# A gated delta-rule layer on one core: the values are turned one projection later in the filling, and the block inverse is eliminated in five shares a step

## The chip, the cores and the metric

One Trainium2 chip, one core of it. The metric is the time of one execution in device microseconds; lower is better.

## What is computed

The input is 4 sequences of 512 tokens and 256 features, layer-normalised to `xn`. Its attention part projects `xn` to queries, keys and values of 16 heads of 128, sends them through a causal convolution of four taps and a silu, normalises queries and keys, and runs the gated delta rule over the tokens of every head:

```python
def step(S, inp):
    q_t, k_t, v_t, g_t, b_t = inp
    S = S * jnp.exp(g_t)[..., None, None]
    kv_mem = jnp.einsum('bhk,bhkv->bhv', k_t, S)
    delta = (v_t - kv_mem) * b_t[..., None]
    S = S + jnp.einsum('bhk,bhv->bhkv', k_t, delta)
    o_t = jnp.einsum('bhk,bhkv->bhv', q_t, S)
    return (S, o_t)
...
o = o * jax.nn.silu(z)
var = jnp.mean(o * o, axis=-1, keepdims=True)
o = o * lax.rsqrt(var + EPS) * norm_weight
return o.reshape(Bs, Ts, VAL_DIM) @ W_out
```

A mixture-of-experts part makes a gate `g` from the same `xn`; the result is `x + s * g` with `s` the attention output.

## The kernel before, in words

A first block (`front`) computes the norm, the decays and the gate. The second (`mixer`) is what the change touches. Its work is 64 heads (4 sequences of 16), each with 512 tokens in 4 chunks of 128. The recurrence over tokens is replaced by one over chunks: a head's masked key products give a triangular matrix per chunk, which is inverted, and then four small steps of `solve`, `outputs` and `state` carry the 128 x 128 state from chunk to chunk.

Every engine runs its own loop `for t in range(LAST)` (L915 for TensorE, L1128 for ScalarE, L1319 for VectorE, L1415 for GpSimd, L706 for SyncE's DMAs), whose order is written by hand; semaphores join them. In step `t`, head `a1 = t - 1` is projected and convolved, `a2 = t - 2` is transposed and its grams are masked, `up = t - 15` has its inverse completed by doubling (`level` 0 to 3), `hc = t - 16` goes through its four chunks, and older heads are normed and written. So steps 1 to 15 only fill (`t < DEPTH`), steps 16 to 64 do everything, and the later ones drain.

On TensorE `project(a, j)` (L760) makes six matmuls of 128x512 for keys, queries or values into one of two banks; a bank is free when the convolution before the last is done. `turn_k`, `turn_q` and `turn_v` transpose keys, queries and values into one bank `B_t`, which `grams` (L791) uses as well. `turn_v` (L801, the rows of line L777 with `mix_vt`) has to wait until VectorE has read the last grams from that bank (`masked`, L1240); `turn_k` waits until ScalarE has copied the turned values out (`values`, L1076), and `turn_q` until it has copied the keys (`keys`, L1062). ScalarE also takes the first tap of each projection (`tap0`, L1039); VectorE adds the other three (`conv`, L1222).

In a full step VectorE takes the first state (`state(hc, 0)`, a copy, L1260), for which TensorE's product L898 must be there; TensorE's `state_in` (L874) multiplies the keys with that state, VectorE forms the residual from it (`residual`, L1250), TensorE's `solve` (L887) applies the inverse, ScalarE copies the result (`delta`, L1108), and `outputs` (L898, L902) gives the next state's product (`state`, L1264) and the output. L843 is `level` 0 of the doubling, which stands on TensorE just ahead of `state_in`. L798 is `grams`.

The diagonal blocks of 32 of the triangular matrices are inverted on VectorE, all 128 blocks of 8 heads (a group) together, column by column (`invert`, L1295): each column is a product (L1308) and a subtraction (L1310) over all partitions, with up to 256 elements; two instructions that fill the start stand ahead of the first column, and a transposed copy (L1317) behind the last. `COLUMNS` (L567) cuts the 31 columns of a group into 16 shares, and `eliminate(c)` (L1322) is called at four places of each step. Group `g` begins in step `8 g + 10` at place 1 and takes 16 places, that is until place 0 four steps on; in the other steps nothing is eliminated. Place 0 stands ahead of the key convolution in a filling step, and ahead of `state(hc, 0)` in a full one. SyncE then stores the inverse and its transpose and loads them where the doubling needs them (`blocks_out`, `blocks_back`, `first_levels`).

Of the kernel before, what the change touches and what calls it, by code (L numbers as in the profile page):

```python
# [16 lines left out]
GH = 8  # L17
# [3 lines left out]
BL = 32  # L21
# [544 lines left out]

COLUMNS = (0, 1, 4, 5, 9, 10, 11, 12, 15, 16, 17, 19, 22, 22, 24, 26, BL - 1)  # L567

# [5 lines left out]
def mixer(nc, ctx, T, D, PS):  # L574
# [54 lines left out]
    with nc.Block() as block:  # L629
# [129 lines left out]
        def _(pe):  # L759
# [155 lines left out]
            for t in range(LAST):  # L915
                a1, a2, up, hc, yh = t - 1, t - 2, t - DEPTH + 1, t - DEPTH, t - DEPTH - 2
                if t < DEPTH:
                    if live(a1):
                        project(a1, KEY)
                    if live(a2):  # L920
                        turn_k(a2)
                        turn_q(a2)
# [14 lines left out]
                    if live(up):  # L937
                        level(up, 3, None)
                    if live(a2):
                        turn_v(a2)  # L940
                    continue

                if live(hc):
                    solve(hc, 0)
# [267 lines left out]
        def _(dve):  # L1212
# [106 lines left out]
            for t in range(LAST):  # L1319
                a1, a2, hc, yq, yh = t - 1, t - 2, t - DEPTH, t - DEPTH - 1, t - DEPTH - 2  # L1320

                def eliminate(c):  # L1322
                    g, k = divmod(4 * t + c - 41, 4 * GH)
                    if 0 <= g < GROUPS and k < len(COLUMNS) - 1:
                        invert(g, k)

                if t < DEPTH:
                    eliminate(0)
                    if live(a1):
                        conv(a1, KEY, (1, 2, 3))  # L1330
                    if live(a2):
                        factors(a2)
                    eliminate(1)
                    if live(a1):
                        conv(a1, QRY, (1, 2, 3))
                    if live(a2):
                        masked(a2, 0)
                        masked(a2, 1)
                    eliminate(2)
                    if live(a1):  # L1340
                        conv(a1, VAL, (1, 2, 3))
                    if live(a2):
                        masked(a2, 2)
                        masked(a2, 3)
                    eliminate(3)
                    continue
# [6 lines left out]
                if live(hc):  # L1353
                    state(hc, 0)

                if live(hc):
                    residual(hc, 1)
                if live(a2):
                    factors(a2)
                if live(a1):  # L1360
                    conv(a1, KEY, (1, 2))
                eliminate(1)
                if live(hc):
# [9 lines left out]
                if live(a1):  # L1373
                    conv(a1, QRY, (1, 2))
                eliminate(2)
                if live(hc):
# [9 lines left out]
                if live(a1):  # L1386
                    conv(a1, VAL, (1, 2, 3))
                eliminate(3)
                if live(hc):
# [123 lines left out]
```

## Time and profile before

| what | value |
|---|---|
| median of 2 runs | 1854.14 us (1853.86 to 1854.43) |
| the profiled execution's own time | 1860.65 us |
| its span, first to last instruction | 1858.9 us |
| TensorE matmul busy | 1572.5 us, 85% |
| VectorE busy | 1187.6 us, 64% |
| ScalarE busy | 963.3 us, 52% |
| GpSimd busy | 675.9 us, 36% |
| mean granted TensorE clock | 0.923 |

A row of the timeline has the start in us from the span's begin, the length, engine, line, operation, the tiles written and read, shapes and a count of merged instructions; in brackets stands how long the engine sat idle before it and what ended that. PE is TensorE, DVE VectorE, ACT ScalarE, POOL GpSimd. The granted clock is a share of 2.4 GHz: 1.0 or 0.5 at any moment.

### The profile page before, as it was taken

Reading aid. Unit: us, or ns where it says so; the run is one execution under the profiler, and the core shown is the slowest. Engines: PE = TensorE matmul, PEld = TensorE weight load, DVE = VectorE, ACT = ScalarE, POOL = GpSimd, SP = SyncE. Lnnn points to the kernel's source line nnn. Section 1 sums busy time; section 2 is a strip of 40 time slices with the busy share of each in tenths; the row PEclk is TensorE's granted clock in tenths of the full one; section 3 lists DMA queues with packets and bytes.
Section 4 is the critical chain, followed back from the end, with each engine's and each line's share of the span. In section 5 each row is a group of like instructions: output and inputs, shape, how many; then the busy total and the mean of one; then the engine's idle time right before and its main releaser. Section 6 shows DMA issues by size and latency. Waiting matters only on the chain.

```text
span 1858.9 us, 34079 instructions
## 1 busy us (share of the span) xinstructions
PE 1572.5 (85%) x11488; PEld 1312.0 (71%) x11488; DVE 1187.6 (64%) x2464; ACT 963.3 (52%) x3139; POOL 675.9 (36%) x615
## 2 busy tenths in 40 slices
PE   4589999666665799899899899889999988988987
PEld 4367887544444578787788778778778877876775
DVE  6555555354468479768867976886797698545222
ACT  2332222244343566576666667667666766733442
POOL 0354232333233344444453444344443443411111
PEclk9989999876677799899999999999999999977999
DMA  3254444433343565666586585567567655644331
GB/s 122 77 164 137 147 133 142 142 105 105 111 141 119 180 221 173 213 217 184 176 253 185 179 253 179 188 205 221 182 206 224 205 194 178 191 129 153 93 118 46
DMA packets 257116, 306.25 MB, mean 165 GB/s; under 512 B 116272, under 2 KB 200880, under 8 KB 240560
## 3 DMA queue, kind: packets, MB, share of 16 engines
q1 hardware_dynamic: 256944, 304.08, 52.4%
q8 instruction: 93, 1.52, 0.3%
q14 instruction: 79, 0.65, 0.1%
HBM read 188.41 MB, written 115.61 MB: 164 GB/s over the span
## 4 chain that ended last, share of the span: by engine, by line
PE 41%; DVE 24%; ACT 8%; issue 7%; POOL 0%; DMA 0%; ACTq 0%; DVEq 0%; POOLq 0%
PE bank L771 10%; DVE mix_acc L1222 8%; DVE mix_xt L1310 5%; PE bank L911 5%; DVE mix_tmp L1308 5%; PE bank L798 4%; PE bank L777 4%; PE bank L827 3%; ACT mix_jk L1016 3%; PE bank L874 3%; PE bank L887 3%; DVE mix_big L1240 2%; PE bank L862 2%; PE bank L892 2%; DVE mix_r L1250 1%
## 5 line engine op out<-in xcount | busy, mean ns | idle before, releaser
L1222 DVE SCALAR_TENSOR_TENSOR mix_acc<-bank,mix_cw,mix_acc 128x511 f32<-128x511 f32 (+2 forms) x576 | 429.3, 745 | 107.1 <-ACT mix_acc L1039 96.7
L1039 ACT ACTIVATE mix_acc<-bank,mix_cw 128x512 f32<-128x512 f32 x192 | 131.7, 686 | 153.8 <-PE bank L771 143.8
L771 PE MATMUL bank<-mix_xh,mix_wl 128*128 128x512 f32 x384 | 188.5, 491 | 19.3 <-POOL mix_wl L1430 15.1
L1440 POOL TENSOR_TENSOR mix_rs<-mix_rs,mix_half 128x4 f32<-128x4 f32 x64 | 67.1, 1048 | 347.7 <-DVE mix_rs L1279 347.7
L798 PE MATMUL bank<-mix_big 128*128 128x256 f32 x512 | 151.0, 422 | 26.3 <-ACTq L1072 26.3
L1436 POOL TENSOR_TENSOR mix_big<-mix_big,mix_cb 128x512 f32<-128x512 f32 x64 | 81.2, 1269 | 251.8 <-PE bank L798 251.8
L771 PE MATMUL bank<-mix_xh,mix_wh 128*128 128x512 f32 x384 | 169.9, 442 | 0.0
L771 PE MATMUL bank<-mix_xl,mix_wh 128*128 128x512 f32 x384 | 168.2, 438 | 0.0
L911 PE MATMUL bank<-mix_wo,mix_yt 128*128 128x256 f32 x512 | 156.6, 411 | 1.4 <-ACT mix_yt L1125 1.4
L1108 ACT ACTIVATE mix_dl<-bank 128x128 f32<-128x128 f32 x256 | 70.9, 277 | 166.5 <-PE bank L887 165.5
L874 PE MATMUL bank<-mix_st,mix_big 128*128 128x128 f32 x384 | 90.7, 319 | 64.7 <-DVE mix_st L1260 53.5
L1250 DVE SCALAR_TENSOR_TENSOR mix_r<-bank,ncum,mix_ld 128x128 f32<-128x128 f32 x192 | 66.5, 346 | 114.8 <-PE bank L874 114.8
L1421 POOL TENSOR_TENSOR mix_kk<-mix_kk,mix_half 128x4 f32<-128x4 f32 x64 | 64.7, 1010 | 198.4 <-DVE mix_be L1234 198.4
L798 PEld LDWEIGHTS bank<-mix_big 128*128 128x128 f32 x512 | 100.1, 215 | 47.2 <-ACTq L1072 35.7
L228 POOL TENSOR_TENSOR moe_hl<-moe_h,moe_hh 128x512 fp32r<-128x512 f32 x56 | 75.9, 1357 | 155.0 <-ACT moe_hh L158 155.0
L1264 DVE SCALAR_TENSOR_TENSOR mix_st<-mix_st,gc,bank 128x128 f32<-128x128 f32 x128 | 44.5, 348 | 136.2 <-PE bank L898 135.2
L827 PE MATMUL bank<-mix_wz,mix_xb 128*128 128x128 f32 x1024 | 126.5, 277 | 0.0
L1430 POOL TENSOR_TENSOR mix_wl<-mix_w,mix_wh 128x768 fp32r<-128x768 f32 x64 | 119.6, 1870 | 6.4 <-ACT mix_wh L1032 6.4
L827 PEld LDWEIGHTS bank<-mix_wz,mix_xb 128*128 128x128 f32 x1024 | 121.5, 195 | 0.0
L1310 DVE TENSOR_TENSOR mix_xt<-mix_xt,mix_tmp 128x31 f32<-128x31 f32 (+15 forms) x248 | 115.0, 464 | 8.5
L874 PEld LDWEIGHTS bank<-mix_st,mix_big 128*128 128x128 f32 x384 | 64.3, 196 | 79.0 <-DVE mix_st L1260 57.2
L186 DVE TENSOR_TENSOR moe_h<-bank,moe_sg 128x512 f32<-128x512 f32 x56 | 38.7, 691 | 125.3 <-issue 54.3
(175 smaller groups left out, 4193.0 us busy)
## 6 DMA issues: line engine op xcount, KB each, us to landing
spill_scratch<-mix_big SPq DMA_DIRECT2D x64, 1024.0 KB, 4.8
mix_ld<-spill_scratch SPq DMA_DIRECT2D x64, 1024.0 KB, 6.2
mix_w<-in_W_heads SPq DMA_DIRECT2D x64, 384.0 KB, 5.3
moe_eb<-eg_rows_scratch SPq DMA_DIRECT2D x64, 256.0 KB, 3.7
decay_scratch<-moe_e SPq DMA_DIRECT2D x64, 256.0 KB, 2.1
mix_e<-decay_scratch SPq DMA_DIRECT2D x64, 256.0 KB, 2.9
mix_cb<-cum_rows_scratch SPq DMA_DIRECT2D x64, 256.0 KB, 3.7
masked_scratch<-mix_big SPq DMA_DIRECT2D x64, 256.0 KB, 2.4
```

What stands on the lines that cost most here:

```text
L771: last = nc.tensor.matmul(PJ[m % 2][:], w[:, a % 2, k, j, :], v[:, x, k, :], start=(i == 0), stop=(i == len(parts) - 1))
L798: nc.tensor.matmul(B_t[:, 256 * (c % 2):256 * (c % 2) + 256], BIG[:, k, chunk(c)], BIG[:, k:q + 1:q - k, chunk(c)], start=True, stop=True) ...
L827: last = nc.tensor.matmul(B_l[:, chunk(c)], xb[:, k, chunk(c)], WZ[:, n % 2, k, :], start=(k == 0), stop=(k == KT_ - 1))
L874: nc.tensor.matmul(B_c[:, chunk(1)], key(n)[:, chunk(c)], ST[:, c % 2], start=True, stop=True).then_inc(S["ks"], 1)
L911: nc.tensor.matmul(B_y[c // 2][:, DM * (c % 2):DM * (c % 2) + DM], YT[:, n % 2, chunk(c)], WO[:, n % 3, :], start=(h == 0 and c % 2 == 0), ...
L1039: nc.scalar.activation(ACC[:, j], PJ[m % 2][:], ACT.Copy, scale=CW[:, a % 4, NTAP * j + 3:NTAP * j + 4]).then_inc(S["t0"], 1)
L1222: nc.vector.scalar_tensor_tensor(out=ACC[:, j, i:NTOK], in0=PJ[m % 2][:, 0:NTOK - i], scalar=CW[:, a % 4, NTAP * j + 3 - i:NTAP * j + 4 - ...
L1250: nc.vector.scalar_tensor_tensor(out=R[:], in0=B_c[:, chunk(1)], scalar=ncum[:, u:u + 1], in1=LD[:, n % 2, VV, chunk(c)], op0=ALU.mult, op ...
L1308: link(nc.vector.tensor_tensor(prod, bc(NB[:, j:j + 1, j + 1:BL], [P, j + 1, m]), bc(XT[:, 0:j + 1, j:j + 1], [P, j + 1, m]), ALU.mult))
L1310: ins = nc.vector.tensor_tensor(XT[:, 0:j + 1, j + 1:BL], XT[:, 0:j + 1, j + 1:BL], prod, ALU.subtract)
L1430: nc.gpsimd.tensor_tensor(WL[:, t % 2], W[:, t % 2], WH[:, t % 2].bitcast(FP32), ALU.subtract).then_inc(S["wl"], 1)
L1436: nc.gpsimd.tensor_tensor(g, g, CB[:, a2 % 2], ALU.mult).then_inc(S["qg"], 1)
```

## The change

`turn_v` of a filling step moves from the end of step `t` to step `t + 1`, behind the projection of that step's keys; in step 16 it comes first, where it stood before in time. The elimination gets five places a step instead of four and `COLUMNS` 20 shares instead of 16.

```diff
-COLUMNS = (0, 1, 4, 5, 9, 10, 11, 12, 15, 16, 17, 19, 22, 22, 24, 26, BL - 1)
+COLUMNS = (0, 1, 4, 5, 7, 9, 10, 11, 12, 13, 15, 16, 17, 19, 20, 22, 22, 24, 26, 27,
+           BL - 1)
...
                 if t < DEPTH:
                     if live(a1):
                         project(a1, KEY)
+                    if live(t - 3):
+                        turn_v(t - 3)
                     if live(a2):
                         turn_k(a2)
                         turn_q(a2)
...
                     if live(up):
                         level(up, 3, None)
-                    if live(a2):
-                        turn_v(a2)
                     continue
 
+                if t == DEPTH:
+                    turn_v(t - 3)
                 if live(hc):
                     solve(hc, 0)
...
                 def eliminate(c):
-                    g, k = divmod(4 * t + c - 41, 4 * GH)
+                    g, k = divmod(5 * t + c - 52, 5 * GH)
                     if 0 <= g < GROUPS and k < len(COLUMNS) - 1:
                         invert(g, k)
...
                     eliminate(0)
                     if live(a1):
                         conv(a1, KEY, (1, 2, 3))
+                    eliminate(1)
                     if live(a2):
                         factors(a2)
-                    eliminate(1)
+                    eliminate(2)
...
                 if live(hc):
                     state(hc, 0)
 
+                eliminate(1)
                 if live(hc):
                     residual(hc, 1)
                 if live(a2):
                     factors(a2)
                 if live(a1):
                     conv(a1, KEY, (1, 2))
-                eliminate(1)
+                eliminate(2)
```

The later places 2 and 3 become 3 and 4, at the same spots. With the new numbers the shares of every place but 0 keep their columns and their spots; only the shares of place 0 are cut: columns 5 to 8 into 5, 6 and 7, 8; 12 to 14 into 12 and 13, 14; 19 to 21 into 19 and 20, 21; 26 to 30 into 26 and 27 to 30. Group 0 falls into filling steps 10 to 14, groups 1 to 6 into full steps, group 7 into steps 66 to 70 of the drain.

On TensorE, in the filling, at the end of step 6 and the begin of step 7 (`mix_vt` holds the values of head 4, `mix_big` the keys and queries, `mix_xh`, `mix_xl` the tokens' parts and `mix_wh`, `mix_wl` the weights'), before:

```order
L771 MATMUL bank<-mix_xh,mix_wh 128x512
L798 MATMUL bank<-mix_big 128x256 x2
L777 MATMUL bank<-ident,mix_vt 128x128 x4
L771 MATMUL bank<-mix_xh,mix_wl 128x512
L771 MATMUL bank<-mix_xl,mix_wh 128x512
L771 MATMUL bank<-mix_xh,mix_wh 128x512
L771 MATMUL bank<-mix_xh,mix_wl 128x512
L771 MATMUL bank<-mix_xl,mix_wh 128x512
L771 MATMUL bank<-mix_xh,mix_wh 128x512
L777 MATMUL bank<-ident,mix_big 128x128 x8
```

And at the same place with the change (line numbers are one higher here):

```order
L772 MATMUL bank<-mix_xh,mix_wh 128x512
L799 MATMUL bank<-mix_big 128x256 x2
L772 MATMUL bank<-mix_xh,mix_wl 128x512
L772 MATMUL bank<-mix_xl,mix_wh 128x512
L772 MATMUL bank<-mix_xh,mix_wh 128x512
L772 MATMUL bank<-mix_xh,mix_wl 128x512
L772 MATMUL bank<-mix_xl,mix_wh 128x512
L772 MATMUL bank<-mix_xh,mix_wh 128x512
L778 MATMUL bank<-ident,mix_vt 128x128 x4
L778 MATMUL bank<-ident,mix_big 128x128 x8
```

The four transposes of the values have moved behind the six matmuls of the next keys and now stand next to the turns of keys and queries.

On VectorE, at the begin of full step 29 (`mix_nb` holds the blocks, `mix_xt` their inverse, `mix_st` the state, `mix_r` the residual), before:

```order
L1284 TENSOR_SCALAR mix_wo<-mix_wo,nw 128x256
L1308 TENSOR_TENSOR mix_tmp<-mix_nb,mix_xt 128x240
L1310 TENSOR_TENSOR mix_xt<-mix_xt,mix_tmp 128x20x12
L1308 TENSOR_TENSOR mix_tmp<-mix_nb,mix_xt 128x231
L1310 TENSOR_TENSOR mix_xt<-mix_xt,mix_tmp 128x21x11
L1308 TENSOR_TENSOR mix_tmp<-mix_nb,mix_xt 128x220
L1310 TENSOR_TENSOR mix_xt<-mix_xt,mix_tmp 128x22x10
L1260 COPY mix_st<-bank 128x128
L1250 SCALAR_TENSOR_TENSOR mix_r<-bank,ncum,mix_ld 128x128
```

And with the change (line numbers three higher):

```order
L1287 TENSOR_SCALAR mix_wo<-mix_wo,nw 128x256
L1311 TENSOR_TENSOR mix_tmp<-mix_nb,mix_xt 128x240
L1313 TENSOR_TENSOR mix_xt<-mix_xt,mix_tmp 128x20x12
L1263 COPY mix_st<-bank 128x128
L1311 TENSOR_TENSOR mix_tmp<-mix_nb,mix_xt 128x231
L1313 TENSOR_TENSOR mix_xt<-mix_xt,mix_tmp 128x21x11
L1311 TENSOR_TENSOR mix_tmp<-mix_nb,mix_xt 128x220
L1313 TENSOR_TENSOR mix_xt<-mix_xt,mix_tmp 128x22x10
L1253 SCALAR_TENSOR_TENSOR mix_r<-bank,ncum,mix_ld 128x128
```

The copy of the first state has moved ahead of the last two of the three columns; the residual follows behind them.

## Rows read from the trace of the kernel before

**Rows 1.** Windows: filling, main steps; busy by engine, then clock, DMA.

```profile
368.40:647.66 279.26, 183.11 (x636) 130.75 (x637) 159.62 (x313) 117.42 (x370) 93.18 (x87) 0.71 0.42 126
647.66:1603.26 955.60, 879.13 (x7468) 760.05 (x7466) 737.82 (x1652) 641.99 (x2203) 414.42 (x387) 0.98 0.64 202
```

**Rows 2.** Waits of the whole span: us in total, times, longest.

```profile
PE bank L874 <- DVE mix_st L1260: 53.5, 32, 3.0
PE bank L777 <- DVE mix_big L1240: 39.7, 16, 4.9
```

**Rows 3.** Timeline of the filling around the turn of the fifth head's values.

```profile
463.09 1.76 PE L798 MATMUL bank<-mix_big 128*128 128x256 f32 x4
...
466.29 0.87 DVE L1240 SCALAR_TENSOR_TENSOR mix_big<-bank,mix_bb,mix_e 128x256 f32<-128x256 f32 x2
...
467.30 0.63 PE L777 MATMUL bank<-ident,mix_vt 128*128 128x128 f32 x4 [2.44 <-DVE mix_big L1240]
...
467.69 0.51 PE L771 MATMUL bank<-mix_xh,mix_wl 128*128 128x512 f32 x1
...
469.71 0.63 PE L771 MATMUL bank<-mix_xh,mix_wh 128*128 128x512 f32 x1
...
470.96 0.59 ACT L1076 ACTIVATE mix_big<-bank 128x512 f32<-128x512 f32 x1
```

**Rows 4.** Timeline: the first and the last of the 13, masked end and copy.

```profile
389.18 0.86 DVE L1240 SCALAR_TENSOR_TENSOR mix_big<-bank,mix_bb,mix_e 128x256 f32<-128x256 f32 x2
...
394.08 0.59 ACT L1076 ACTIVATE mix_big<-bank 128x512 f32<-128x512 f32 x1
...
618.24 0.86 DVE L1240 SCALAR_TENSOR_TENSOR mix_big<-bank,mix_bb,mix_e 128x256 f32<-128x256 f32 x2
...
623.52 0.59 ACT L1076 ACTIVATE mix_big<-bank 128x512 f32<-128x512 f32 x1
```

**Rows 5.** Windows, VectorE alone: third filling step with elimination; all four.

```profile
583.42:601.15 17.73, 15.33 (x32) 0.81 0.47 156
...
sum 73.22, DVE 59.33; mean DVE 14.83
```

**Rows 6.** Timeline of VectorE in a main step without elimination.

```profile
842.63 0.29 DVE L1260 COPY mix_st<-bank 128x128 f32<-128x128 f32 x1 [1.76 <-PE bank L898]
...
845.47 0.35 DVE L1250 SCALAR_TENSOR_TENSOR mix_r<-bank,ncum,mix_ld 128x128 f32<-128x128 f32 x1 [2.55 <-PE bank L874]
```

**Rows 7.** Timeline of main step 29, third of its group's four.

```profile
903.06 0.40 DVE L1308 TENSOR_TENSOR mix_tmp<-mix_nb,mix_xt 128x240 f32<-128x240 f32 x1
...
903.50 0.41 DVE L1310 TENSOR_TENSOR mix_xt<-mix_xt,mix_tmp 128x240 f32<-128x240 f32 x1
...
905.20 1.19 POOL L1412 TENSOR_TENSOR mix_big<-mix_big,mix_kk 128x512 f32<-128x512 f32 x1
...
905.53 1.11 DVE L1308 TENSOR_TENSOR mix_tmp<-mix_nb,mix_xt 128x220 f32<-128x220 f32 x1
...
907.09 0.29 DVE L1260 COPY mix_st<-bank 128x128 f32<-128x128 f32 x1
...
907.44 0.49 PE L874 MATMUL bank<-mix_st,mix_big 128*128 128x128 f32 x2 [1.83 <-DVE mix_st L1260]
...
907.97 0.35 DVE L1250 SCALAR_TENSOR_TENSOR mix_r<-bank,ncum,mix_ld 128x128 f32<-128x128 f32 x1 [0.58 <-PE bank L874]
...
909.87 0.63 PE L887 MATMUL bank<-mix_r,mix_big 128*128 128x128 f32 x2
...
912.95 0.35 DVE L1264 SCALAR_TENSOR_TENSOR mix_st<-mix_st,gc,bank 128x128 f32<-128x128 f32 x1 [2.50 <-PE bank L898]
```

**Rows 8.** Windows: main step 29, and step 32 without elimination; columns as in rows 1.

```profile
903.60:925.29 21.69, 19.52 (x159) 16.86 (x158) 17.85 (x42) 13.41 (x47) 8.90 (x9) 0.92 0.58 191
...
965.65:983.82 18.17, 17.84 (x160) 15.61 (x158) 11.40 (x26) 13.34 (x47) 8.40 (x9) 1.00 0.60 199
```

**Rows 9.** Timeline of main step 30, fourth of its group: the second state.

```profile
934.13 0.35 DVE L1264 SCALAR_TENSOR_TENSOR mix_st<-mix_st,gc,bank 128x128 f32<-128x128 f32 x1 [0.89 <-PE bank L898]
```

More of the change, by code:

```diff
@@ L1338, in _ @@
                         masked(a2, 1)
-                    eliminate(2)
+                    eliminate(3)
                     if live(a1):
@@ L1344, in _ @@
                         masked(a2, 3)
-                    eliminate(3)
+                    eliminate(4)
                     continue
@@ L1374, in _ @@
                     conv(a1, QRY, (1, 2))
-                eliminate(2)
+                eliminate(3)
                 if live(hc):
@@ L1387, in _ @@
                     conv(a1, VAL, (1, 2, 3))
-                eliminate(3)
+                eliminate(4)
                 if live(hc):
```

## The prediction

> **What bounds the kernel now.** I read the profile by stages first. The program falls into a front part, 15 filling steps (368 to 648 us), 49 main steps that still project (648 to 1603 us) and a tail behind them [rows 1]. In the filling TensorE is busy for 183 of 279 us and its granted clock is 0.71 of 2.4 GHz on average; in the main steps it is busy for 879 of 956 us at 0.98. So the filling is a chain of waits, the main part is nearly full. The view of waits then names two that this change is about: TensorE waits for VectorE's last masked product before it turns the values (39.7 us, 16 times), and for the first state of a head before `state_in` (53.5 us, 32 times) [rows 2].
>
> The timeline of one filling step shows the first [rows 3]. The grams end at 464.85. VectorE ends the masked products at 467.16. TensorE turns the values at 467.30, and only behind that come the six matmuls of the next keys, 467.69 to 470.34, and ScalarE's copy of the turned values at 470.96. The turn of the keys waits for that copy (one bank serves all turns), and the rest of the step hangs on it. From masked end to copy: 3.80 us. The reader should see that TensorE stood idle for 2.44 us while the next projection was free to run.
>
> The timeline of VectorE in a main step without elimination shows two holes: 1.76 us before the first state, 2.55 us between that state and the first residual [rows 6]. In a step with elimination the column products stand in front of the state: TensorE waits 1.83 us for it, the hole behind shrinks to 0.58, and the second state waits again, 2.50 us [rows 7]. The other steps of this kind repeat the pattern.
>
> **Filling: the turn moved behind the next key projection.** 13 turns move (heads 0 to 12); the fourteenth stands where it stood. No instruction is added, and ScalarE, GpSimd and SyncE keep their order. The stretch from masked end to the copy was, in the order of the heads, 4.04, 3.54, 2.79, 3.84, 3.80, 3.72, 3.60, 2.79, then four with elimination beside them (4.00, 4.25, 3.98, 4.28), then 4.42 (whole for the fifth, ends for the first and the last of the 13: [rows 3, 4]). Behind the change it is the 0.14 us to the turn, the turn itself (0.63, or 1.09 at the lower clock) and the step to ScalarE: 0.9 us. The nine without elimination sum to 32.5, less 9 x 0.9: 24.4 us. The moved projection starts at the grams' end. It has the 2.31 us to the masked end for 2.65 us of work at the lower clock, so part of it can stick out: I take off 0.3 in each of nine, leaving 21.7. What hides it is VectorE's last convolution and masked products; were that cover gone, its 2.65 us would return, 13 times.
>
> In the four steps with elimination VectorE may become the end. Over them it is busy 59.3 of 73.2 us, so 13.9 us are to be had in all; the third has only 2.40 [rows 5]. The chain alone would give 16.5 less 4 x 0.9, 12.9 us. I hold each step to VectorE's idle time less 0.5: the third then gives 1.9 instead of 3.1, and the others lose 0.2 together, which leaves 11.5. From that I take 1, because the inverse of the first group now ends behind the key convolution while the step that needs it comes sooner. Filling: 21.7 + 10.5 = 32 us. Bounds: 21 us, if each of nine gains only 1.9 (the shortest stretch, 2.79 less 0.9) and the four gain 1; 59 us, if in addition the clock rose. At 1.0 the 183 us of TensorE work at 0.71 would shrink by 53; half of that, 27, is what I let a chain of waits give back.
>
> **Main steps: the front share split in two.** A group of eight heads is eliminated over four steps and a bit. Only one share in each of four steps changes: before, three to five columns in front of the first state (with the copy of the inverse in the last of them); now one or two columns in front, the rest behind it. Every other share keeps its place and columns. The work is the same, so VectorE gains only what it idled. In the step shown the first pair of products takes 0.85 us (903.06 to 903.91) [rows 7]; the state can then run and TensorE finds it in time. The rest follows and the residual comes straight behind it, its product long done. So the 0.58 us are filled, and I count 0.55 a step. What is late next differs. In the first two steps of a group a further share stands behind the residual, so VectorE stays the bound and 0.55 is all. In the third and fourth none does: there the second state still waited 0.89 us (2.50 where the clock fell) [rows 7, 9]. Now `solve` can follow the residual at once, instead of behind the delayed query projection (909.87, 1.55 us after the residual's end), and I leave 0.15 of the wait: 0.55 + 0.74 = 1.29. A group: 2 x 0.55 + 2 x 1.29 = 3.7; six groups: 22 us.
>
> The step shown has a granted clock of 0.92 against 1.00 in a plain step [rows 8]: behind TensorE's 1.83 us of waiting a stretch ran at 1.2 GHz. Its price is 2.50 - 0.89 = 1.6 us. Seven of the 24 steps show such a drop behind this wait in the same view; one stands here. TensorE now waits less there but still some, ahead of `solve`; I credit half, 5.6 us. Main: 22 + 5.6 = 28 us. Bounds: 13 (24 x 0.55) and 34 (all seven drops gone). The inverse is copied about 0.3 us later (the state's 0.29 stands in front); SyncE reaches its store later than that, so I cost it at nothing. If SyncE came to wait, level 0 of the next head would stall in front of `state_in`.
>
> A page bears on the shares' own length. Of the column products one takes 0.40 us, another of nearly the same size 1.11 [rows 7]. The Trainium skill (GPSIMD Engine Reference, Key points) says that GpSimd shares its SBUF interfaces with VectorE, with contention for instructions of two SBUF inputs, as these are. The trace agrees: a GpSimd product of 1.19 us had begun 0.33 us ahead of the long one [rows 7]. By that rule a share that meets one more GpSimd instruction loses about 0.7 us, 20 us over 28 steps, and the time would be 1812; the shares move by one copy of 0.29 us, so I take nothing.
>
> **Tail.** Group 7 has four such steps too. No projection hides anything there, so I count the 0.55 alone, 4 x 0.55 = 2 us; between nothing, if the chain waits elsewhere, and 6, if each step also lost a drop of 1.6.
>
> **Sum.** 32 + 28 + 2 = 62 us off the profiled execution's 1860.65 (span 1858.9 and 1.75 around it): 1798.7. The median of the runs is 6.5 us below that execution, so 1792.
>
> **Rivals.**
>
> Rival 1: VectorE sets the end in every elimination step. For it: 2.40 us of spare time in the tightest filling step [rows 5]. Against it: the waits of 0.89 and 2.50 in the third and fourth steps. Then the filling gives 21.7 + 4, the main part 13: 39 us, 1815.
>
> Rival 2: The wait only moves. `solve` waits for the residual as long as TensorE waited for the state, and the drops of the clock stay. For it: the residual still stands behind the same products. Against it: the query projection now runs meanwhile. The filling alone remains: 32 us, 1822.
>
> Rival 3: The clock rises in the filling. TensorE's longest wait of a step goes and projection, grams and projection follow each other. For it: the clock is at 1.0 in the main steps, where waits are short [rows 1, 8]. Against it: the turns of keys and queries still wait for ScalarE's copies inside each filling step. Then 59 + 34 + 4 = 97 us, 1757. The Trainium skill (TensorE: Matmul & The Clock Gate, Part 1, What's actually happening) holds that the throttled clock is the default and activity releases it; the 0.71 and 0.98 agree with it, and by it this rival gains.
>
> Rival 4: Slower: the clock falls. TensorE's waits become fewer but longer, ahead of `solve` and behind the turn of the values, and each leaves a stretch at 1.2 GHz. In the filling at 0.5 throughout, 183 x 0.71 / 0.5 = 260 us of work, 77 more, half of it on the chain: 38. In the 17 elimination steps that have no drop now, 1.6 each: 27. Against the 56 us without the credit that is 9 us slower: 1863. It decides from a mean clock under about 0.55 in the filling together with 0.92 in every elimination step. Against it: the summed waits shrink in both places.
>
> **Numbers.** Forecast 0.60, rival 1 0.14, rival 2 0.07, rival 3 0.15, rival 4 0.04. Two per cent of 1854, 37 us, is about what a measurement of this kernel can tell from no change: the line lies at 1817. Forecast, rival 3 and half of rival 1 lie beyond it: 0.82 faster. Rivals 2 and 4 and the rest of 1 are within, less 0.02 for a deeper fall of the clock: 0.16 same, 0.02 slower. The range runs from rival 3 to rival 2: 1760 to 1822.
>
> **What would show it.** Right: TensorE's wait for the masked products before the turn nearly gone from the view of waits, the copy of the values about 0.9 us (up to 1.5) behind the masked end, filling steps shorter by 2.5 to 3 us, the masked ends of the third elimination step 15.8 instead of 17.73 us apart, plain main steps still at 18.17 [rows 8]; `state_in`'s wait for the first state gone in 24 steps, the residual with no wait before it, a shorter wait at `solve` in its place; elimination steps shorter by 0.5 in the first two of a group and by 1.2 to 2.9 in the last two. Wrong: filling steps shorter by under 1.5 us, a wait of TensorE for the residual as long as the old one, a filling clock under 0.65, or plain main steps that change.

## The result and the profile after

The changed kernel takes 1767.50 us (median of 2 runs, 1765.94 to 1769.06) against 1854.14 before: a ratio of 0.9533 with a 95% interval of 0.9492 to 0.9574, so 4.7% faster. I had forecast 1792 in a range of 1760 to 1822, with rival 3 (the clock rises) at 1757: sign and range hold, and the time lies nearer to rival 3 than to the forecast. The profiled execution took 1765.94 us, 94.7 less than that of before, where my sum had 62.

I cut both executions at the same four marks: the end of the first head's masked products, and the end of `gated` (the last instruction of a full step's chain) in steps 16, 64 and 70. So the tail here is steps 65 to 70. Windows of before: filling, main, tail. The columns are start and end, length in us, busy time and count of PE, PEld, DVE, ACT and POOL, granted clock, DMA share, GB/s:

```profile
390.05:662.60 272.55, 183.23 (x706) 131.94 (x707) 154.78 (x310) 116.27 (x373) 92.44 (x87) 0.71 0.46 138
662.60:1618.95 956.35, 880.41 (x7478) 761.87 (x7477) 737.91 (x1654) 643.01 (x2210) 412.30 (x385) 0.98 0.64 201
1618.95:1727.04 108.09, 90.50 (x728) 77.62 (x727) 49.40 (x138) 37.93 (x145) 18.54 (x18) 0.78 0.44 132
```

The same windows of after:

```profile
389.08:613.79 224.71, 157.16 (x700) 116.33 (x701) 154.96 (x310) 117.26 (x372) 92.78 (x87) 0.83 0.54 168
613.79:1535.44 921.65, 869.80 (x7479) 751.32 (x7478) 734.51 (x1655) 642.76 (x2210) 410.81 (x385) 0.99 0.66 209
1535.44:1632.49 97.05, 80.00 (x728) 69.02 (x727) 48.17 (x137) 37.98 (x145) 18.23 (x18) 0.88 0.49 147
```

The filling gave 47.8 us (32 forecast), the main steps 34.7 (28), the tail 11.0 (2). The remaining 1.2 us lie ahead of the first mark and behind the last. VectorE, ScalarE and GpSimd are nearly as busy as before in each stretch. TensorE's busy time in the filling fell from 183 to 157 us, though the kernel has no matmul less (the six of the window that are missing are a key projection that now ends ahead of the first mark): the products ran at a mean clock of 0.83 in place of 0.71.

The timeline of the filling after the change, around the turn of the sixth head's values, one head on from [rows 3]:

```profile
459.64 0.59 PE L799 MATMUL bank<-mix_big 128*128 128x256 f32 x2
...
460.09 0.50 PE L772 MATMUL bank<-mix_xh,mix_wl 128*128 128x512 f32 x1
...
461.35 0.40 PE L772 MATMUL bank<-mix_xh,mix_wh 128*128 128x512 f32 x1
...
462.36 0.86 DVE L1243 SCALAR_TENSOR_TENSOR mix_big<-bank,mix_bb,mix_e 128x256 f32<-128x256 f32 x2
...
463.37 0.63 PE L778 MATMUL bank<-ident,mix_vt 128*128 128x128 f32 x4 [1.62 <-DVE mix_big L1243]
...
464.04 0.60 ACT L1079 ACTIVATE mix_big<-bank 128x512 f32<-128x512 f32 x1 [1.56 <-PE bank L778]
```

The six products of the next keys are over at 461.75, 1.5 us ahead of the masked end at 463.22; the copy of the values begins 0.82 us behind that end, where it was 3.80. In all 13 steps it is 0.81 or 0.82. A product of 128x512 now takes 0.39 to 0.40 us here, against 0.63 in [rows 3]: this stretch runs at the upper of the two clock levels (granted clock 1.00 from 459 to 465 us).

In the view of waits the wait for the first state, 53.5 us in [rows 2], is down to 3.8 us in 5 waits, and `solve` waits for the residual in its place (13.8 us, 31 times before). The wait ahead of the turns is halved, from 39.7 us; it did not nearly go, as the prediction had it, because the six products are over before VectorE is:

```profile
PE bank L888 <- DVE mix_r L1253: 30.7, 43, 3.0
...
PE bank L778 <- DVE mix_big L1243: 19.3, 16, 2.2
...
PE bank L875 <- DVE mix_st L1263: 3.8, 5, 2.4
```

### The profile page after: what moved, and what is told of

It is laid out like the page before. It is cut to its first block, busy times and chain, and to the rows that moved or that the text cites. A ratio compares the mean times of both kernels' runs of the same rounds, so it can differ in the third digit from the quotient of the medians.

```text
span 1764.1 us, 34083 instructions
## 1 busy us (share of the span) xinstructions
PE 1528.2 (87%) x11488; PEld 1278.9 (72%) x11488; DVE 1183.4 (67%) x2464; ACT 965.1 (55%) x3139; POOL 674.7 (38%) x615
## 4 chain that ended last, share of the span: by engine, by line
PE 38%; DVE 25%; ACT 7%; issue 6%; DMA 2%; SPq 1%; POOL 1%; ACTq 0%; DVEq 0%; POOLq 0%
DVE mix_acc L1225 9%; PE bank L772 7%; PE bank L912 5%; DVE mix_xt L1313 5%; DVE mix_tmp L1311 5%; PE bank L828 4%; PE bank L799 3%; PE bank L778 3%; PE bank L888 3%; ACT mix_jk L1019 3%; PE bank L875 2%; DVE mix_big L1243 2%; PE bank L863 2%; PE bank L893 2%; DVE mix_r L1253 2%
## 5 line engine op out<-in xcount | busy, mean ns | idle before, releaser
L772 PE MATMUL bank<-mix_xh,mix_wl 128*128 128x512 f32 x384 | 183.1, 477 | 19.4 <-POOL mix_wl L1435 14.1
L799 PE MATMUL bank<-mix_big 128*128 128x256 f32 x512 | 141.1, 400 | 30.2 <-ACTq L1075 26.4
L772 PE MATMUL bank<-mix_xh,mix_wh 128*128 128x512 f32 x384 | 161.7, 421 | 0.0
L772 PE MATMUL bank<-mix_xl,mix_wh 128*128 128x512 f32 x384 | 161.0, 419 | 0.0
L912 PE MATMUL bank<-mix_wo,mix_yt 128*128 128x256 f32 x512 | 152.9, 403 | 1.4 <-ACT mix_yt L1128 1.4
L799 PEld LDWEIGHTS bank<-mix_big 128*128 128x128 f32 x512 | 92.9, 200 | 48.9 <-ACTq L1075 34.1
L169 ACT ACTIVATE moe_sg<-bank 128x512 f32<-128x512 f32 x56 | 33.3, 595 | 158.4 <-PE bank L238 158.4
L1311 DVE TENSOR_TENSOR mix_tmp<-mix_nb,mix_xt 128x31 f32<-128x31 f32 (+15 forms) x248 | 113.6, 458 | 5.3 <-DMA mix_nb<-masked_scratch 1.6
```

The source lines that it names most:

```text
L772: last = nc.tensor.matmul(PJ[m % 2][:], w[:, a % 2, k, j, :], v[:, x, k, :], start=(i == 0), stop=(i == len(parts) - 1))
L799: nc.tensor.matmul(B_t[:, 256 * (c % 2):256 * (c % 2) + 256], BIG[:, k, chunk(c)], BIG[:, k:q + 1:q - k, chunk(c)], start=True, stop=True) ...
L912: nc.tensor.matmul(B_y[c // 2][:, DM * (c % 2):DM * (c % 2) + DM], YT[:, n % 2, chunk(c)], WO[:, n % 3, :], start=(h == 0 and c % 2 == 0), ...
L1311: link(nc.vector.tensor_tensor(prod, bc(NB[:, j:j + 1, j + 1:BL], [P, j + 1, m]), bc(XT[:, 0:j + 1, j:j + 1], [P, j + 1, m]), ALU.mult))
```

## The experiments

Every run stood beside runs of the kernel before on its own chip (medians 1855 to 1859 us); ratios are to those. The stretches are read from windows at the three marks, in each run's profiled execution.

| run | median us | ratio, 95% interval | filling | main | tail |
|---|---|---|---|---|---|
| before | 1854.14 | | 272.5 | 956.4 | 108.1 |
| after | 1767.50 | 0.9533, 0.9492 to 0.9574 | 224.7 | 921.6 | 97.1 |
| turn alone | 1814.19 | 0.9757, 0.9726 to 0.9788 | 227.8 | 955.2 | 102.7 |
| split alone | 1807.45 | 0.9727, 0.9692 to 0.9763 | 271.0 | 924.9 | 94.5 |
| before, turn's wait filled | 1827.29 | 0.9833, 0.9791 to 0.9876 | 243.7 | 960.2 | 102.9 |
| before, trimmed products | 1823.16 | 0.9811, 0.9761 to 0.9862 | 239.7 | 958.9 | 102.7 |
| before, products in main | 1839.08 | 0.9916, 0.9886 to 0.9946 | 271.2 | 948.6 | 97.8 |
| after, share all behind | 1800.84 | 0.9682, 0.9644 to 0.9720 | 227.8 | 941.0 | 110.6 |
| after, 13 products | 1763.70 | 0.9513, 0.9483 to 0.9543 | 223.5 | 924.3 | 93.3 |
| after, trimmed products | 1752.06 | 0.9430, 0.9376 to 0.9484 | 212.6 | 921.7 | 93.1 |
| after, early fills | 1761.70 | 0.9502, 0.9474 to 0.9531 | 228.2 | 911.5 | 95.6 |
| both, 13 products | 1750.33 | 0.9439, 0.9414 to 0.9464 | 223.6 | 908.5 | 98.1 |
| both, trimmed | 1743.15 | 0.9370, 0.9316 to 0.9423 | 209.9 | 912.4 | 95.6 |

**Do the two parts add?** The turn alone, on the kernel before:

```diff
                         project(a1, KEY)
+                    if live(t - 3):
+                        turn_v(t - 3)
...
-                    if live(a2):
-                        turn_v(a2)
```

> Only the turn of the values moves; the elimination keeps its four places. Theory: the filling's gain belongs to the turn and the main part's and drain's to the split, and they add up. Then the filling is about 46 us shorter than before (a little less than with both, since the front shares of group 0 still stand before the key convolution), the copy of the values follows the masked end by 0.8 us, the granted clock of the filling rises from 0.70 to about 0.82, the main steps stay as before: some 1808 us. Rival: the turn alone gives only the 32 us of the chain and the clock rose because of the split: about 1822 us.

And the split of the shares alone, which is the rest of the change:

> Only the elimination changes; the turn of the values stands at the end of the filling step. Theory: main part 35 us shorter, drain 11 us shorter, filling nearly unchanged (0 to 3 us): some 1807 us, and no wait of state_in for the first state in the full steps. Rival: part of the main part's gain came from the other phase in which the clock's stretches fell after a shorter filling; then the drops of the clock in the third and fourth steps of a group are still there in several groups and the gain is 25 us or less: 1820 us and above.

The turn gave 44.7 us in the filling and 1.2 in the main steps, the split 31.5 in the main steps and 1.5 in the filling. Each part acts in its own stretch, and the two ratios multiply to 0.949, just below the lower end of the change's own interval. With the split alone the third and fourth steps of every group ran at a clock of 1.00, as in all seven runs that have the split of the change; in the four with the order of before and nothing added there, six to eight of the twelve ran at 0.92 or below.

**Is the filling's surplus the clock?** On the kernel before, eight products that nobody reads fill TensorE's wait ahead of each turn; the chain of waits stays:

```diff
+                        for _ in range(8):
+                            nc.tensor.matmul(B_y[0][:, 0:DM], ident[:], ident4[:, 0:DM], start=True, stop=True)
                         turn_v(a2)
```

> The kernel before with eight added matmuls of 128x256 on constants ahead of each turn of the values in the filling; their product is written to a bank that is not in use yet and not read. They take about 1.7 us at the higher clock and lie in TensorE's wait of 2.2 to 3 us for the masked products. If the filling's gain beyond the 32 us was the clock alone, which rises because TensorE has no long wait left there, the clock of the filling rises here too and the filling becomes 10 to 16 us shorter without any change of the chain. Rival: the clock follows from the shorter step, not from the wait; then it stays near 0.70 and the time is the same or up to 10 us longer.

The filling's window in that run:

```profile
388.90:632.60 243.70, 186.24 (x916) 145.17 (x915) 156.77 (x311) 116.40 (x373) 92.56 (x87) 0.92 0.51 155
```

More work on TensorE, nothing taken away, and 28.8 us less: nearly twice the upper end of what I expected. The clock went from 0.71 to 0.92.

**Chain and clock apart.** First the changed kernel with 13 such products a step, in the waits that are left:

```diff
                         turn_v(t - 3)
+                        busy(3)
...
                         turn_k(a2)
+                        busy(3)
...
                         project(a1, QRY)
+                    if live(a2):
+                        busy(7)
```

`busy(k)` makes k of them.

> The changed kernel; in each filling step of TensorE 13 extra products of 128x256 whose results nobody reads stand where it still waits: 3 behind the turn of the values, 3 behind the turn of the keys, 7 behind the query projection. The chain of waits is that of the changed kernel. Theory (gain of the turn = a shorter chain plus a clock that rose by itself, and part of the clock is still to be had): mean granted clock of the filling from 0.83 to over 0.90, filling from 225 us to 208 to 216, the time 1751 to 1759. Against the kernel before with its own extra products (244 us at 0.92) that leaves about 30 us for the chain alone at an equal clock, near the 32 forecast. Rival (all of the 48 us are chain, and the clock no longer counts): filling 223 to 228 whatever the clock, the time 1766 to 1771. Main steps the same in both.

The clock came to 0.98, yet the filling stayed at 223.5 us as the rival said. But the rival was not shown by that: the first eight masked ends stood 14.75 or 14.76 us apart, all seven times, with the copy of the keys 2.54 us behind them instead of 2.22. The products themselves stood in the way. So I cut them to 2, 2 and 4 and left them out of steps 10 to 14, where VectorE eliminates:

> The changed kernel with fewer extra products, 2 behind the turn of the values, 2 behind the turn of the keys and 4 behind the query projection, and none in steps 10 to 14 where VectorE eliminates; nobody reads them. Theory A (the 13 of the earlier run stood in the way: they held the turn of the keys back by 0.3 us and the first grams by about 1 us; without that a clock near 1.0 still shortens the chain): the free filling steps 13.6 to 14.1 us apart instead of 14.3 to 16.6, filling 212 to 218 us, the time 1754 to 1761. Theory B (the free steps of the changed kernel are held by ScalarE and VectorE, and TensorE's clock no longer counts): steps 14.6 to 15.2, filling 222 to 226, the time 1764 to 1769.

The kernel before got nearly the same products (3 ahead of the turn of the values, 2 behind that of the keys, 4 behind the query projection):

> The kernel before with nearly the same extra products in the same waits as in the trimmed run of the changed kernel (3 ahead of the turn of the values, 2 behind the turn of the keys, 4 behind the query projection, none in steps 10 to 14; nobody reads them). With the clock high in both, the difference of the two is the shorter chain alone. If it is what I worked out for the chain in free steps at full clock (masked end to copy 2.8 us before, 0.8 after: 2 us a step), the free steps are 2 us apart, nine of them 18 us, and the filling is 234 to 246 us, the time 1818 to 1828. If the clock was the whole gain, the free steps are as long as in the changed kernel with its extra products, within 0.5 us.

Four windows now tell the two causes apart. Each holds the first seven filling steps, from one masked end to the one seven steps on. Before:

```profile
390.05:527.38 137.33, 91.20 (x266) 64.15 (x266) 63.44 (x119) 54.17 (x175) 44.38 (x42) 0.64 0.38 114
```

After:

```profile
389.08:495.53 106.45, 72.22 (x266) 53.23 (x266) 62.70 (x120) 55.01 (x175) 44.72 (x42) 0.82 0.47 148
```

Before with the trimmed products:

```profile
388.81:495.09 106.28, 82.96 (x392) 64.18 (x392) 63.16 (x119) 54.26 (x175) 44.66 (x42) 1.00 0.49 148
```

After with the trimmed products:

```profile
389.29:481.75 92.46, 80.10 (x378) 60.95 (x378) 62.50 (x120) 55.03 (x175) 44.83 (x42) 1.00 0.54 170
```

Divided by seven, a step takes 19.62 and 15.21 us, and with the clock at 1.00 in both 15.18 and 13.21. So the shorter chain is worth 1.97 us a step at the upper level, and the change's 4.41 holds another 2.44 that are the clock's. The chain's size can be read off the rows. In the run of before with the trimmed products, masked end (448.67 + 0.87) to copy is 2.79 us:

```profile
448.67 0.87 DVE L1248 SCALAR_TENSOR_TENSOR mix_big<-bank,mix_bb,mix_e 128x256 f32<-128x256 f32 x2
...
452.33 0.59 ACT L1084 ACTIVATE mix_big<-bank 128x512 f32<-128x512 f32 x1
```

and in that of after with them 0.81:

```profile
441.27 0.86 DVE L1252 SCALAR_TENSOR_TENSOR mix_big<-bank,mix_bb,mix_e 128x256 f32<-128x256 f32 x2
...
442.94 0.60 ACT L1088 ACTIVATE mix_big<-bank 128x512 f32<-128x512 f32 x1 [1.59 <-PE bank L778]
```

2.79 less 0.81 is 1.98, the difference of the steps. The theory of the trimmed run held: steps of 13.21, below the 13.6 to 14.1 expected, a filling of 212.6, and a time 2 us below the range given. Before gained 32.8 us in the filling by extra products, the changed kernel 12.1: the change had already taken most of what the clock had to give.

**Do the drops of the clock make the main part's surplus?** On the kernel before, six products that nobody reads stand in TensorE's wait ahead of `state_in`, in the third and fourth elimination step of each group:

```diff
                     level(up, 0, hc)
+                if live(a1) and t % 8 in (5, 6):
+                    again(a1, 6)
```

> The kernel before; in the third and fourth main step of each group with elimination (steps 21, 22, 29, 30 and so on to 61, 62) TensorE makes the first product of the next query projection six times more, just ahead of state_in, where it waited for the first state (1.83 us in step 29); nobody reads these products, and the order on every other engine stays. Theory (seven of these twelve steps are 1.6 us or more longer because the clock fell behind that wait): no drop is left, all twelve steps at about 19.85 and 19.72 us, the main stretch from 956 to 943 to 946, the time 10 to 13 us less, 1841 to 1845 beside a kernel before of 1854. That would make the seven drops the missing half of the credit in my forecast. Rival (the drops come from another wait, or the extra products hold state_in up): the seven long steps stay or all twelve become longer, the time 1852 to 1862.

Windows of step 29 in the kernel before and, next, in this run (its main and tail windows first):

```profile
902.82:924.27 21.45, 19.28 (x157) 16.62 (x156) 17.64 (x42) 13.42 (x46) 8.66 (x8) 0.92 0.58 194
```

```profile
661.40:1610.00 948.60, 892.08 (x7550) 768.77 (x7550) 738.14 (x1654) 643.13 (x2210) 412.37 (x385) 0.99 0.64 203
1610.00:1707.80 97.80, 79.55 (x731) 68.41 (x730) 49.33 (x137) 37.94 (x145) 18.53 (x18) 0.90 0.49 146
899.56:919.40 19.84, 19.25 (x162) 16.41 (x161) 17.65 (x43) 13.42 (x46) 8.66 (x8) 1.00 0.63 210
```

`state_in` stands 4.63 us into the step in this run and 4.62 before, so the chain is the same, and the step is 1.61 us shorter by the clock alone. All twelve steps lost their drops: 19.83 or 19.84 in the third of a group, 19.72 to 19.75 in the fourth, together 237.4 us against 249.7. The seven drops cost 12.3 us. The main stretch gained less, 7.8, because two steps that begin a group took 24.4 and 24.5 us in this execution, at a clock of 0.86; why it fell there was not tried. In five of the twelve steps of before the clock stayed at 1.00 behind the same wait (1.83 us in step 53 as in step 29), so the wait makes a drop likely and not certain.

**Does the pair ahead of the state matter?** The changed kernel with the whole of each front share behind the first state:

```diff
-COLUMNS = (0, 1, 4, 5, 7, 9, 10, 11, 12, 13, 15, 16, 17, 19, 20, 22, 22, 24, 26, 27,
+COLUMNS = (0, 1, 4, 5, 5, 9, 10, 11, 12, 12, 15, 16, 17, 19, 19, 22, 22, 24, 26, 26,
```

> The change with all columns of the front share behind the first state and none ahead of it. Theory: the pair that stands ahead fills VectorE's wait for the first state's product; without it that wait comes back, 0.3 to 0.9 us in the first three steps of a group, so full steps of that kind grow by 0.3 to 1 us: 10 to 20 us in all, 1778 to 1788 us. Rival: TensorE sets those steps and finds the residual in time either way; then the time stays within 3 us of the changed kernel's 1767.

It cost 33 us by the medians, 28 by the ratios (the two stood beside different runs of before), more than I expected either way. The first two steps of a group grew by 1.09 and 0.90 us (20.50 and 21.16), and the fourth by up to 2. Its `solve` waits for the residual in step 22:

```profile
722.68 0.35 DVE L1253 SCALAR_TENSOR_TENSOR mix_r<-bank,ncum,mix_ld 128x128 f32<-128x128 f32 x1
...
723.09 0.59 PE L888 MATMUL bank<-mix_r,mix_big 128*128 128x128 f32 x2 [1.78 <-DVE mix_r L1253]
...
716.47:736.84 20.37, 18.36 (x145) 15.46 (x144) 16.22 (x39) 12.30 (x44) 8.47 (x8) 0.92 0.67 206
```

The same step of after:

```profile
711.89:730.28 18.39, 16.64 (x146) 14.08 (x145) 16.18 (x39) 12.31 (x44) 8.46 (x8) 1.00 0.63 212
```

A wait of 1.78 us at another instruction brings the drop back: clock 0.92, 2 us more. It does so in four of the six groups (20.10 to 20.38 us); in steps 38 and 46 the same wait leaves the clock at 1.00, and the step takes 18.7 us. This is rival 2, made to happen by the table alone. The tail was 13.5 us longer too, at a clock of 0.77.

**A better version.** The slowest main steps left were those that begin a group (21.4 to 22.4 us). The two instructions that fill the start of the inverse stand there behind the residual, while VectorE waits 2.55 us ahead of it. They were moved up one place, behind the first state:

```diff
-                if k == 0:
+                if k < 0:
...
+                    if k == 5 * GH - 1 and 0 <= g + 1 < GROUPS:
+                        invert(g + 1, -1)
```

> The changed kernel; the two instructions that fill the start of a group's inverse stand one place earlier, behind the first state of the same step (or, in the filling, ahead of the key convolution at the same offset) and no longer beside the first column. Theory (VectorE sets the end of a group's first step, 21.5 to 22.4 us against 18.2 in a plain one, and the fills stand on its path there behind the residual): those steps 0.8 to 1.2 us shorter, seven of them, 6 to 8 us in all, the time 1759 to 1762. Rival (the fills only fill a hole there, the columns behind them are the bound): no step changes by over 0.3 us, the time 1765 to 1769.

The timeline of its step 18 shows the fill in the hole:

```profile
637.47 0.91 DVE L1305 MEMSET mix_xt<- 128x1024 f32 x1 [0.16 <-issue]
...
639.90 0.35 DVE L1253 SCALAR_TENSOR_TENSOR mix_r<-bank,ncum,mix_ld 128x128 f32<-128x128 f32 x1 [1.33 <-issue]
...
634.96:654.34 19.38, 18.72 (x165) 16.34 (x164) 15.26 (x41) 14.00 (x48) 8.40 (x8) 1.00 0.80 240
```

and the same step of after:

```profile
631.17:653.60 22.43, 20.27 (x163) 17.46 (x162) 16.06 (x41) 13.86 (x47) 8.36 (x8) 0.92 0.70 207
```

The six main steps of this kind are now 19.2 to 20.3 us, 1.3 to 3.1 less, with a drop of the clock gone in the one shown; the two that had no drop on either side gained 1.28. The six gave 13.8 us, a drop in step 35 took 3.1 back, and the main stretch is 10.1 us shorter. The run's time says less, its interval reaches into that of the change alone. With the extra products on top:

> Both edits on top of the changed kernel: the 13 extra products of each filling step, which nobody reads, and the earlier fills. If the two gains lie in different stages they add: the time 1744 to 1752. If the extra products gain nothing, 1759 to 1764; if the earlier fills gain nothing, 1751 to 1759.

> The changed kernel with the earlier fills of the inverse and the trimmed extra products, which nobody reads. By theory A of the trimmed run the two gains add: the time 1744 to 1752. By theory B only the earlier fills count: 1757 to 1763. The run with 13 extra products and the earlier fills gave 1750.3; the trimmed one is the better only below 1748.

The trimmed one takes 1743.15 us, 6.3% less than before with an interval clear of the change's (0.9316 to 0.9423 against 0.9492 to 0.9574). Against the version with 13 products (0.9414 to 0.9464) the intervals still touch; the filling tells them apart, 209.9 against 223.6 us. In its filling and main part the gains stand beside each other:

```profile
389.70:599.60 209.90, 166.83 (x828) 127.22 (x829) 154.24 (x310) 117.17 (x372) 92.77 (x87) 0.90 0.57 180
599.60:1512.00 912.40, 868.04 (x7478) 749.97 (x7477) 729.82 (x1655) 643.01 (x2210) 410.93 (x385) 1.00 0.67 211
```

## Why the prediction was right, and where its sizes were off

**Filling, the nine plain steps: 21.7 forecast, 38.3 measured** (178.6 us before, 140.2 after, between the masked ends). The mechanism was right: the copy comes 0.81 us behind the masked end (0.9 forecast). The step that failed is "The nine without elimination sum to 32.5, less 9 x 0.9: 24.4 us": it prices the stretch alone, at the level at which it happened to run, and leaves the rest of the step as long as it was; the clock stood in a rival only. The runs at equal clock put 1.97 us a step on the chain; carried over to all nine that is 17.7, and the other 20.6 would be the clock's. Only the first seven were compared so: of the 30.9 us that they gave, 13.8 are the chain's and 17.1 the clock's. The ninth gave 7.1 alone, 22.75 us before at a clock of 0.57 and 15.68 after at 0.89; in the run of before with products in main, whose order is the same there, it took 18.77, so some of that is the luck of one execution. The 0.3 a step that I took off for a projection that sticks out was not needed: it ended 1.5 us ahead of the masked end in the row above.

**Filling, the four steps with elimination: 10.5 forecast, 10.8 measured.** That the two agree so well is in part luck. VectorE in the four steps of after, the third and the sum, as in [rows 5]:

```profile
544.15:561.01 16.86, 16.06 (x33) 0.80 0.50 165
...
sum 62.40, DVE 59.02; mean DVE 14.75
```

62.4 us against 73.2, with 3.4 us idle left of 13.9. The third gained 0.87 and not 1.9: 0.80 idle as against the 0.5 forecast, VectorE busy 0.73 us longer, and one instruction more in the window (33 against 32). The others made that up. Two more runs show what else acts here, the trimmed products on the changed kernel (which add nothing in these steps) and the filled waits on the kernel before:

```profile
498.49:566.35 67.86, 45.05 (x152) 32.64 (x152) 59.77 (x125) 31.43 (x100) 25.88 (x24) 0.75 0.54 164
...
525.18:592.68 67.50, 49.41 (x212) 38.19 (x213) 59.62 (x123) 31.00 (x100) 25.84 (x24) 0.92 0.53 162
```

With the order of after these four steps took 62.4, 67.4, 67.9 and 65.2 us (after, early fills, trimmed, both trimmed), with that of before 73.2, 76.4 and 77.1 (before, products in main, trimmed), so the means lie 9.9 apart and single runs differ by up to 5.5. And the clock alone (0.81 to 0.92) took the kernel before from 73.2 to 67.5 with its chain as it was. So VectorE was not the only bound that I held it to be; it sets the end of the third step, which left it 0.80 us idle in all four runs of after's order, and there rival 1 was right. How much of the 10.8 is the clock's is not shown. The end of the filling, behind the last of these steps, took 1.4 us more than before: 38.3 + 10.8 - 1.4 = 47.7.

**Main steps: 28 forecast, 34.7 measured.** The timeline of step 29, third of its group, which answers to [rows 7]:

```profile
847.45 0.40 DVE L1311 TENSOR_TENSOR mix_tmp<-mix_nb,mix_xt 128x240 f32<-128x240 f32 x1
...
848.33 0.29 DVE L1263 COPY mix_st<-bank 128x128 f32<-128x128 f32 x1
...
848.53 1.24 DVE L1311 TENSOR_TENSOR mix_tmp<-mix_nb,mix_xt 128x231 f32<-128x231 f32 x1
...
849.92 0.49 PE L875 MATMUL bank<-mix_st,mix_big 128*128 128x128 f32 x2
...
850.96 0.39 DVE L1311 TENSOR_TENSOR mix_tmp<-mix_nb,mix_xt 128x220 f32<-128x220 f32 x1
...
851.80 0.35 DVE L1253 SCALAR_TENSOR_TENSOR mix_r<-bank,ncum,mix_ld 128x128 f32<-128x128 f32 x1
...
852.21 0.49 PE L888 MATMUL bank<-mix_r,mix_big 128*128 128x128 f32 x2 [0.41 <-DVE mix_r L1253]
...
854.48 0.35 DVE L1267 SCALAR_TENSOR_TENSOR mix_st<-mix_st,gc,bank 128x128 f32<-128x128 f32 x1 [0.20 <-PE bank L899]
```

`state_in` runs with no wait, the residual follows with none, `solve` waits 0.41 us, the second state 0.20 (0.15 forecast). Its window, and the plain step that answers to [rows 8]:

```profile
847.20:865.81 18.61, 17.87 (x156) 15.28 (x155) 17.68 (x42) 13.43 (x46) 8.58 (x8) 1.00 0.68 223
...
903.39:921.57 18.18, 17.85 (x158) 15.61 (x157) 11.39 (x28) 13.36 (x46) 8.41 (x8) 1.00 0.63 210
```

Without a drop on either side the four steps of a group gained 0.87, 0.55, 1.23 and 1.32 us, 23.8 for six groups where I had 22. The mis-sized term is "I credit half, 5.6 us" for the drops: none came back in these steps, and the seven cost 12.3, one of them (step 22, 22.32 us long) 2.6 and not 1.6. 23.8 + 12.3 is 36.1; the other main steps took 1.4 more.

**GpSimd's share of the ports.** The Trainium skill (GPSIMD Engine Reference, Key points) names contention for instructions of VectorE with two SBUF inputs. The product of 1.24 us above agrees: its neighbour behind takes 0.39, and two GpSimd products ran from 848.47 to 850.67, beside the long one. Not every meeting costs that: in the trace of after all 37 products of this line over 0.7 us long lay beside a GpSimd instruction, but so did 50 that stayed below 0.7. And the shares lost no more to them in all. The groups of after:

```profile
L1313 DVE TENSOR_TENSOR mix_xt<-mix_xt,mix_tmp 128x31 f32<-128x31 f32 (+15 forms) x248 | 114.1, 460 | 8.5
...
L1311 DVE TENSOR_TENSOR mix_tmp<-mix_nb,mix_xt 128x31 f32<-128x31 f32 (+15 forms) x248 | 113.6, 458 | 5.3 <-DMA mix_nb<-masked_scratch 1.6
```

Before they were 115.0 and 113.1 us: taking nothing for it was right, and the 20 us of that estimate did not come.

**Tail: 2 forecast, 11.0 measured, of which some 7.5 belong to the change.** The term that was mis-sized is again a stretch without its clock. The order of before gave 108.1, 102.7, 102.9, 102.7 and 97.8 us there (before, and the four runs with its shares), a mean of 102.8; the split order gave 97.1, 94.5, 93.3, 93.1, 95.6, 98.1 and 95.6 (the last three with the early fills), a mean of 95.3. Much of the difference between the two traces is one step at a lower clock. Step 67 before:

```profile
1651.76:1672.83 21.07, 17.80 (x116) 15.22 (x116) 8.70 (x26) 5.67 (x21) 2.09 (x2) 0.60 0.21 66
```

and after:

```profile
1567.89:1582.21 14.32, 11.32 (x120) 9.67 (x120) 8.61 (x25) 5.68 (x21) 2.09 (x2) 1.00 0.31 97
```

At equal clock the gain is what I forecast. Step 68 ran at 1.00 in both, before and after:

```profile
1672.83:1687.31 14.48, 11.80 (x124) 10.14 (x123) 9.30 (x26) 5.67 (x21) 2.23 (x2) 1.00 0.43 132
...
1582.21:1596.12 13.91, 11.26 (x120) 9.67 (x120) 8.93 (x26) 5.68 (x21) 2.09 (x2) 1.00 0.44 137
```

That is 0.57 us. At 1.00 step 67 took 14.94 us with the order of before (products in main) and 14.32 after, step 69 14.34 (products in main) and 13.80 (split alone). So the shorter chain gives about 0.55 a step, as counted. The rest of the 7.5 stands beside a clock of 0.78 to 0.90 over the tail with the order of before and 0.88 to 0.93 with that of after; no run set the two apart there, and what sets that clock step by step was not tried.

**The rivals.** Rival 3 had the clock's part nearly right: at most 27 us in the filling, where the runs at equal clock point to 20.6 in the plain steps. It had the clock at 1.0; it came to 0.83 only, and that held the filling at 47.8 us, below this rival's 59. With the trimmed products (0.89, and 1.00 in the first seven steps) the gain is 59.9. So the measured time lies between forecast and rival because the clock rose part of the way, which the forecast did not foresee: that 1767.5 is inside the range is owed to rival 3 being its lower end. The page that I cited beside it (the Trainium skill, TensorE: Matmul & The Clock Gate, Part 1, What's actually happening) says that the throttled clock is the default and activity releases it; the filled wait agrees, 0.71 to 0.92 with nothing but products added. Rival 2 came up only with the whole share behind the state, and rival 4 had the sign of the clock wrong: it rose in every stretch.

## What to carry to other kernels

Price a stretch at the clock level that it will have after the change, not the one in which the trace shows it: where a change shortens TensorE's longest wait in a step that runs well below 1.0, the rest of the step gets cheaper as well, here by more than the chain itself. To learn how much of a stretch is the clock, fill a wait with products that nobody reads and compare at equal clock, and keep them short of the wait's end: thirteen gave 1 us, eight gave 12. Where another engine already bounds a step, neither the chain nor the clock gives more than that engine's idle time.

## What the runs showed that I had not expected

- Work that nobody reads made the kernel before faster: 28.8 us of 272.5 in the filling by eight products of 128x256 a step, and 1.7% of the whole time.
- A wait of 1.8 us on TensorE cost 1.6 us more behind it, by the clock alone: with `state_in` at the same offset, step 29 fell from 21.45 to 19.84 us as soon as the wait was filled. In five of the twelve third and fourth steps of before such a wait left the clock at 1.00.
- Executions with one order of instructions in the tail differ by 10 us there alone (97.8 to 108.1), beside a clock of 0.78 to 0.90 there; a gain of a few us in that stretch cannot be read from one trace.
